# Node stage of layers 0 and 1: table products one step later, in two halves, with two result banks

## The diff under test

turn_h and flatten_h work on group k - 3 in step k and stand early in the lists of TensorE and ScalarE. multiply_h and take_out are split into two halves of two blocks, placed between the layer products and between the copies. The table products alternate between two result banks, and a product waits for the copy of the block two before it. To make room, prod0 and prod1 lie in one bank. keep1 works on group k - 1, right after norm_a. `staged` adds a last step for the larger lag.

```diff
@@ -640,6 +640,11 @@
 
             return min(NB, BLOCKS - g * NB)
 
+        def half_of(g, half):
+
+            blocks = range(rows_of(g).start, rows_of(g).stop)
+            return blocks[2 * half:2 * half + 2]
+
         def chained(dve, name):
 
             done, links = sem(name), [0]
@@ -721,8 +726,9 @@
                 y, u, q, r, hid0 = (sb("n0_" + n, [P, 2, 2, NC], F32, ctx) for n in ("y", "u", "q", "r", "hid"))
                 flip0, flip1 = bank("n0_flip", ctx, D, NC), bank("n1_flip", ctx, 3 * DE, NC)
                 hid0_p, hid1_p = [bank(f"n0_hidp{j}", ctx, P, NC) for j in range(2)], bank("n1_hidp", ctx, P, NC)
-                prod0, prod1 = bank("n0_prod", ctx, P, NB, D), bank("n1_prod", ctx, P, NB, D)
-                tail_p = bank("n1_tail", ctx, P, 512)
+                prods = bank("n0_prods", ctx, P, 2 * NB, D)
+                prod0, prod1 = prods[:, 0:NB, :], prods[:, NB:2 * NB, :]
+                tail_p = [bank(f"n1_tail{s}", ctx, P, 3 * P) for s in range(2)]
                 bias_p = hid1_p
                 shifted = sem("n0_shifted")
                 (prepped, bias_made, agg0_made, cat_made, capped, squared, hid0_made, x1_made, h_made) = (
@@ -858,7 +864,7 @@
 
                         def norm_d(g):
                             scaled(g, 2, h).then_inc(h_made, 1)
-                        staged([(finish0, 0), (norm_a, 2), (finish1, 0), (norm_b, 2), (cap, 0), (keep1, 0), (mish, 1), (norm_c, 2), (square, 0),
+                        staged([(finish0, 0), (norm_a, 2), (keep1, 1), (finish1, 0), (norm_b, 2), (cap, 0), (mish, 1), (norm_c, 2), (square, 0),
                                 (norm_d, 2)])
                         dve.wait_ge(h_made, NG)
 
@@ -913,10 +919,12 @@
                             n = blocks_in(g) * P
                             act.copy(flath[0:D, g % 2, 0:n], flip1[0:D, 0:n]).then_inc(flath_made, 1)
 
-                        def take_out(g):
-                            for b in range(rows_of(g).start, rows_of(g).stop):
-                                act.wait_ge(tail_made, b + 1)
-                                act.copy(qkv[:, b, :], tail_p[:, 0:3 * P]).then_inc(out_made, 1)
+                        def take_out(half):
+                            def part(g):
+                                for b in half_of(g, half):
+                                    act.wait_ge(tail_made, b + 1)
+                                    act.copy(qkv[:, b, :], tail_p[b % 2]).then_inc(out_made, 1)
+                            return part
 
                         def root(j):
                             def part(g):
@@ -927,8 +935,8 @@
                                 act.wait_ge(varlog_made[j], g + 1)
                                 act.activation(stat[:, j, 4, 0:n], stat[:, j, 3, 0:n], ACT.Exp, scale=-0.5).then_inc(root_made[j], 1)
                             return part
-                        staged([(flatten0, 0), (root(0), 2), (biased, 0), (flatten1, 0), (root(1), 2), (relu1, 0), (expo, 0),
-                                (root(2), 2), (invert, 0), (flatten_h, 2), (take_out, 2)])
+                        staged([(flatten0, 0), (flatten_h, 3), (root(0), 2), (biased, 0), (take_out(0), 3), (flatten1, 0), (root(1), 2),
+                                (relu1, 0), (expo, 0), (take_out(1), 3), (root(2), 2), (invert, 0)])
                         act.wait_ge(out_made, BLOCKS)
 
                     @block.tensor
@@ -993,14 +1001,17 @@
                                 mm = pe.transpose(flip1[0:D, i * P:(i + 1) * P], h[:, g * NB + i, :], eye)
                             mm.then_inc(turnedh, 1)
 
-                        def multiply_h(g):
-                            pe.wait_ge(flath_made, g + 1)
-                            for i in range(blocks_in(g)):
-                                wait(pe, out_made, g * NB + i)
-                                pe.matmul(tail_p[:, 0:3 * P], flath[:, g % 2, i * P:(i + 1) * P], wg[:, :],
-                                          start=True, stop=True).then_inc(tail_made, 1)
-                        staged([(turn0, 0), (hide0, 0), (turn1, 0), (hide1, 0), (multiply1, 0), (turn_h, 2), (multiply_h, 2),
-                                (multiply0, 1)])
+                        def multiply_h(half):
+                            def part(g):
+                                pe.wait_ge(flath_made, g + 1)
+                                for b in half_of(g, half):
+                                    i = b - g * NB
+                                    wait(pe, out_made, b - 1)
+                                    pe.matmul(tail_p[b % 2], flath[:, g % 2, i * P:(i + 1) * P], wg[:, :],
+                                              start=True, stop=True).then_inc(tail_made, 1)
+                            return part
+                        staged([(turn0, 0), (turn_h, 3), (hide0, 0), (multiply_h(0), 3), (turn1, 0), (hide1, 0), (multiply_h(1), 3),
+                                (multiply1, 0), (multiply0, 1)])
 
         def nodes2():
```

## What the kernel has to compute

```python
# layer 0, node side (aggr is the sum over a node's edges)
nodes  = (1.0 + epsilon) * nodes + aggr
hidden = mish(concat([nodes, glob]) @ W1 + b1)          # 128 -> 256
x = layernorm(x + hidden @ W2 + b2)                     # 256 -> 64
# layer 1, node side (sum, max and mean over a node's edges)
h = relu(concat([seg_sum, seg_max, seg_mean, u]) @ W1 + b1)   # 97 -> 128
x = layernorm(x + h @ W2 + b2)                          # 128 -> 64
# layer 2, first part
h = layernorm(x, ln1_g, ln1_b)
q, k, v = h @ Wq + bq, h @ Wk + bk, h @ Wv + bv         # 64 -> 3 * 128
```

## The kernel as it stood

| what | before |
|---|---|
| time, median of 3 (lowest to highest) | 5219.81 us (5214.14 to 5225.63) |
| the profiled execution's own time | 5225.21 us |
| its span in the profile | 5223.4 us |
| granted TensorE clock, mean of the span | 0.837 |
| busy share of the span: PE, DVE, ACT, POOL | 64%, 73%, 38%, 70% |
| first to last table product of the node stage (starts, in the span) | 2371.8 to 2546.3 us |

### Its profile

The page is one execution under the profiler, slowest core; times in us unless marked ns, Lnnn a source line. Parts: engine busy times, 40 slices in busy tenths (PEclk is TensorE's granted clock), DMA queues, the critical chain, the costliest instruction groups (busy, mean ns, idle before and its releaser), DMA issues. The chain is left out here.

```text
span 5223.4 us, 84388 instructions
## 1 busy us (share of the span) xinstructions
PE 3318.1 (64%) x16460; PEld 2117.6 (41%) x16460; DVE 3800.9 (73%) x8727; ACT 1987.8 (38%) x4473; POOL 3646.9 (70%) x3613
## 2 busy tenths in 40 slices
PE   3355555554455555555588888888886566666666
PEld 2355455453233333332244544544444333333333
DVE  8566666665455555555499999999996677777775
ACT  8311111111444444433245455455552344443442
POOL 6677777776777777751377777777763777777774
PEclk9999999999755555555699999999995888888886
DMA  2233333332666666640266666666651555555552
GB/s 50 47 75 77 74 76 76 74 76 60 211 231 226 228 223 226 226 145 22 90 188 186 186 189 188 188 187 186 190 169 47 158 175 170 171 175 170 172 172 77
DMA packets 706799, 764.70 MB, mean 146 GB/s; under 512 B 259197, under 2 KB 538496, under 8 KB 706752
## 3 DMA queue, kind: packets, MB, share of 16 engines
q1 hardware_dynamic: 419424, 396.48, 25.9%
q0 software_dynamic: 121952, 207.85, 14.6%
q10 hardware_dynamic: 165376, 159.86, 8.8%
HBM read 474.29 MB, written 289.52 MB: 146 GB/s over the span
## 5 line engine op out<-in xcount | busy, mean ns | idle before, releaser
L1573 POOL DMA_INDIRECT e_kv<-kv_tab,e_idx x808 | 908.9, 1125 | 367.0 <-issue 195.6
L1768 POOL DMA_INDIRECT e_bg<-b_tab,e_idx x808 | 827.6, 1024 | 257.9 <-issue 226.2
L608 POOL DMA_INDIRECT rec_s<-r_rec,r_place_i x808 | 822.5, 1018 | 248.0 <-issue 226.0
L1338 POOL DMA_INDIRECT e_x<-in_x,e_idx x707 | 734.5, 1039 | 237.1 <-issue 203.9
L570 PE MATMUL r_got<-r_seen,r_hot_t 128*128 128x25 f32 x1616 | 379.5, 388 | 450.7 <-issue 322.9
L570 PEld LDWEIGHTS r_got<-r_seen,r_hot_t 128*128 128x128 f32 x1616 | 359.7, 328 | 466.8 <-issue 324.7
L512 DVE SCALAR_TENSOR_TENSOR r_junk<-r_row,key,consts 128x128 bf16<-128x128 int32 x808 | 237.9, 350 | 346.4 <-DMA r_row<-in_src_flat 346.4
L1851 DVE SCALAR_TENSOR_TENSOR e_bg<-e_wd,weight_s,e_bg 128x128 f32<-128x128 f32 x808 | 230.6, 347 | 264.7 <-DMA e_bg<-b_tab,e_idx 264.7
L589 ACT CAST r_hot_t<-r_flip 128x512 f32<-128x512 bf16 x202 | 118.2, 585 | 719.5 <-PE r_flip L555 719.5
L1494 DVE TENSOR_SCALAR e_cap<-e_y 128x512 f32<-128x512 f32 x101 | 48.1, 476 | 459.7 <-ACT e_y L1462 450.4
L1808 PE MATMUL e_z<-e_h,e_w 128*128 128x512 f32 x404 | 270.0, 756 | 155.3 <-ACT e_h L1828 155.3
(11 more groups left out here) (309 smaller groups left out, 8954.7 us busy)
## 6 DMA issues: line engine op xcount, KB each, us to landing
run<-e_rows ACTq DMA_DIRECT2D x404, 256.0 KB
run<-e_rows ACTq DMA_DIRECT2D x202, 260.0 KB
r_row<-in_src_flat SPq DMA_DIRECT2D x202, 256.0 KB
q_rows<-e_zero SPq DMA_DIRECT2D x101, 512.0 KB
a_rows<-e_zero SPq DMA_DIRECT2D x101, 512.0 KB
e_qg<-q_rows SPq DMA_DIRECT2D x202, 256.0 KB
e_ag<-a_rows SPq DMA_DIRECT2D x202, 256.0 KB, 3.9
e_keep<-keep_d SPq DMA_DIRECT2D x303, 128.0 KB
```

The costliest lines, as they stand in the source:

```text
L608: pool.indirect_dma_start(rec_s, bass.IndirectOffsetOnAxis(place_i[:, ch.s, t:t + 1], 0), rec[:, ch.s, t, :], None).then_inc(sent[ch.s], 16)
L1338: pool.indirect_dma_start(sent_x[:, un.s, q, h, :], None, a["x"], bass.IndirectOffsetOnAxis(idx[:, un.s, h, q:q + 1], 0)).then_inc(got[un. ...
L1573: pool.indirect_dma_start(kv_g[:, ch.s, t, :], None, kv_tab, bass.IndirectOffsetOnAxis(idx[:, ch.s, t:t + 1], 0)).then_inc(got[ch.s], 16)
L1768: pool.indirect_dma_start(b_g[:, ch.s, t, :], None, b_tab, bass.IndirectOffsetOnAxis(idx[:, ch.s, t:t + 1], 0)).then_inc(got[ch.s], 16)
```

## Timing with the edit

Faster: a run takes 1.6% less time than it did.

| what | before | after |
|---|---|---|
| time, median of four (lowest to highest) | 5218.39 us (5214.14 to 5225.63) | 5137.54 us (5121.44 to 5142.16) |
| ratio, with its 95% interval | | 0.9838 (0.9813 to 0.9863) |
| profiled execution, its span | 5225.21 us, 5223.4 us | 5134.60 us, 5132.8 us |
| node stage: first gather to the next stage's first load | 2301.64 to 2557.89: 256.25 us | 2301.03 to 2468.86: 167.83 us |

The kernel is faster by 81 us by the medians, by 71 to 98 us by the interval. The node stage alone lost 88.4 us in the profiles, of the 90.6 us by which the spans differ: the rest of the kernel is as it was to within 2.2 us.

A forecast was written before the change was run, and what follows sets the result against it. TensorE was taken to bound the node stage's new round at about 23 us; about 46 us from four full rounds and 20 from two short ones, less a few at the end, gave 65 us less, 5155 us, range 5134 to 5178.

The forecast's parts named there:

- The cause, as forecast: Node stage, layers 0 and 1: layer-0 products follow mish at once, ending VectorE's 74.4 us of waiting over seven groups.
- the 24.7 us that VectorE waits before keep1: Node stage: keep1 moves to where its input is long done; its waiting cost 24.7 us.
- a round of about 23 us: Node stage: TensorE bounds the new full round at about 23 us instead of 34.60, with VectorE's 18 beside it.
- 2 to 3 us of hand-overs: TensorE's new round: estimated flat copies between turn and product, 2 to 3 us on top of 20.72 us busy.
- next four rounds: Four full rounds of the node stage: 11 to 12 us saved in each, about 46 us.
- last two, short rounds: Last two short rounds of the node stage: about 20 us more saved.
- a few us lost: End of the node stage: ScalarE's table copies stand ahead of the last group's roots, costing a few us.
- the rival that the prediction gave little: Node stage: three engines wait for each other, rounds near 37 us, extra step adds 10, about 5240 us; chance "little".
- denser work would raise the clock: Node stage: if so, the round falls to VectorE's 18 us plus waits, some 10 us more off.

## Review

### Why the prediction was right in its direction and too small in its sum

**The cause, as forecast.** The forecast was 65 us less, 5155 us. The kernel became 81 us faster (5218.39 to 5137.54 us) because TensorE, which goes through its list in order, no longer makes the table products between a group's h (the normed rows that go into the table) and the next group's layer-0 products, whose input was ready long before. VectorE's wait for those products fell from 74.4 us in the node stage to 4.1. This is shown by undoing the order: with two result banks and the moved keep1 but the old order, without delay and halves, the kernel gained only 38 us and the wait was still 58.7 us. It is shown from the other side by moving the layer-0 products alone ahead of the table products: the wait fell to 1.2 us, but the gain was only 22 us, because ScalarE's row-norm roots, behind its table copies in that list, then held VectorE up for 35.3 us, and keep1's wait grew from 24.7 to 31.3 us.

**The order does not carry the gain alone.** Of the 88.4 us that the node stage lost, the moved layer-0 products by themselves were worth 30.2 us, and two banks and the moved keep1 without the order 36.4 us. The new order, put on top of those two, brought the other 52.0 us. Taken back alone from the changed kernel, keep1's move costs the stage 25.4 us and the second bank 10.1 us; without the bank the kernel's total (5138.44 us) is not to be told from 5137.54. What the step of delay and the halves are each worth is not shown, nor whether the moved layer-0 products, the two banks and the moved keep1 would do without them.

**keep1.** The prediction named the 24.7 us that VectorE waits before keep1, its step on the layer-1 products, and took it for granted that its move would end it. It did: the wait is gone. With keep1 alone put back into the changed kernel a round took 25.09 us instead of 19.5, and the kernel gained 59 us instead of 81. But the sum counted rounds only, and over half of that wait (13.8 us) lay ahead of them, as said below.

**The step that failed: a round of about 23 us.** The prediction let TensorE set the round. It took TensorE's 20.72 us of busy time in the old round and added, as an estimate, 2 to 3 us of hand-overs, in which TensorE waits for flat copies. The full rounds took 19.09, 19.89 and 19.53 us. Both terms were too large:

- Busy time of the old round held the ends of products that stood alone. A table product alone took 1.65 us. With the next one right behind it, a product took 1.28 us of TensorE (0.64 us for each of its two records). Eight records cost 5.7 us instead of 6.6. In all TensorE's round fell from 20.72 to between 18.8 and 19.2 us.
- The hand-overs leave TensorE idle for about 0.7 us in a round, not 2 to 3. In the old round its waits for the three flat copies were 1.16, 0.67 and 0.67 us, which is the size of the estimate. The turn of h now stands behind the turn of layer 0 and covers the copy that the hidden products wait for. Only the flat copy of layer 1 (0.67 us) is left.

With every table product made twice, the round grew by 5.0 of the 5.1 us that the added products cost. So TensorE sets the new full rounds, as the prediction said, though VectorE is close behind: the round in which TensorE had only 16.44 us to do still took 19.09. The round was sized 3.5 us too long. The Trainium skill, "TensorE: Matmul & The Clock Gate", section "Back-to-back issue gap", gives N / 1.2 ns as the gap between products of N columns at the lower clock, and its section "Single matmul latency" (219 + N) / 1.2 ns for one alone, for bf16. By an estimate from these two formulas of that page, that is 0.32 and 0.50 us for 384 columns. The trace of these float32 products agrees in kind, with other numbers: in a row, a record of 384 columns starts 0.64 us after the one before it, and each lasts about 0.85 us.

**Where the missing time lies.** Cut at its seven h products, the node stage gained:

| stretch | before, us | after, us | gained | forecast |
|---|---|---|---|---|
| up to the first h (from the first gather) | 67.42 | 58.98 | 8.4 | none |
| next four rounds | 133.93 | 75.57 | 58.4 | 46 |
| last two, short rounds | 41.49 | 19.86 | 21.6 | 20 |
| last h to the next stage's first load | 13.41 | 13.42 | 0.0 | a few us lost |

The 12 us in the four rounds are mostly the mis-sized round (3.5 us in each of the three that are full). The fourth, which the sum also took for a full one of 34.60 us, went from 30.13 to 17.06 us, 1.5 us more than forecast. The 8.4 us ahead of the first h were left out of the sum: there keep1 waited three times, 13.8 us in all, before any table product was made. In the kernel before:

```profile
2326.38 0.42 DVE L805 TENSOR_TENSOR n_o<-n_prod,w1b 128x256 f32<-128x256 f32 x1 [5.34 <-PE n_prod L976]
...
2341.95 0.42 DVE L805 TENSOR_TENSOR n_o<-n_prod,w1b 128x256 f32<-128x256 f32 x1 [5.36 <-PE n_prod L976]
...
2362.50 0.42 DVE L805 TENSOR_TENSOR n_o<-n_prod,w1b 128x256 f32<-128x256 f32 x1 [3.11 <-PE n_prod L976]
```

With keep1 alone put back, that stretch took 67.43 us again. The 20 us for the last two rounds came near the 21.6 measured, but the prediction gives no working for them, so this is no evidence for it. Its sum leaves 1 us for the loss at the end that it calls a few us (46 and 20 less 65); none showed. ScalarE's table copies ahead of the last group's roots did what was feared (VectorE's last two waits for a root were 1.79 and 1.12 us instead of 0.6 each), but too little to show in the last rounds. Nor did the three engines hold each other up at rounds near 37 us, the rival that the prediction gave little.

**The clock.** The prediction allowed that denser work would raise the clock, which would take off some 10 us more. It did not come about: TensorE's busy share of a round rose from 60% to 97%, and the granted clock in these windows stayed at 0.50.

### What to carry to other kernels

On an engine that works in program order, look for work that nobody waits for soon standing ahead of work whose input is ready and whose result is the next thing another engine needs; delay it by a step and cut it into pieces that fit between the others. Then check the lists of the other engines: the copies and small operations that belong to the delayed work must not stand ahead of what the path needs there. When sizing the new round from busy times of the old one, take products in a row at their spacing, not at their length when alone.

### What the runs showed of the hardware

TensorE at a busy share of 97% over rounds of 19.5 and 19.9 us, and of 97% (23.90 of 24.57 us) in the run with doubled table products, stayed at the granted clock of 0.50, the lower of its two levels. The later edge stage of the same executions, with a busy share of about 0.8 in the slices of the profile's page, shows 0.9 and more, and so do the page's early slices, with about 0.5. What separates the two was not tried here.
